# Last batch of a graph layer: transposed rows by planes instead of by TensorE, outputs in place

## Chip, cores, metric

One core of one Trainium2 chip. The time is the device time of one launch in microseconds (us), the median of the runs. The kernel is written by hand: every engine has its own instruction stream, and semaphores tie the streams together.

## What is computed

```python
h = relu(layernorm(x))                      # x: 8 x 1024 x 512
z_l, z_g, v = h @ W_lang.T, h @ W_grav.T, h @ W_V.T
zn  = z_l / norm(z_l)
A_l = max(zn @ zn.T, 0) * not_eye           # 1024 x 1024, symmetric
A_g = exp(-d2(z_g) / (2 sigma^2)) * not_eye # symmetric
K_l = (A_l * adj) / rowsum;  K_g = (A_g * adj) / rowsum
K   = w * K_l + (1 - w) * K_g
out = x + (K @ v) @ W_O.T                   # W_V and W_O are folded into one matrix
```

## The kernel before

There are B = 8 batches, and in each 1024 rows, cut into T = 8 row blocks of 128 (called rows 0 to 7 here). Products run as three float16 passes (high x high, high x low, low x high). A_l (m = L) and A_g (m = G) are symmetric, so that only the upper triangle is computed. It stands in `tri`.

A batch has these stages, each with its own order on every engine:

- **diag**, then the products **v** (TensorE, `v_piece`, two float16 parts made by ScalarE `high` and VectorE `low`).
- **off**: 20 pieces of the upper triangle (`off_pieces`, 56 tiles in all) through a ring of four PSUM banks (`ring_bank`); VectorE's `finish` frees a bank (L958). ScalarE's `exp_row` makes A_g of a row (L760). Before the first `finish`, a 1 MB row of norms must have come back through DRAM (`write_row`, `load_rows`, L454 and L459). VectorE masks rows 0 and 1 between the pieces (`MASK_AT`).
- **rows**: for each row i VectorE masks the L half and the G half with the adjacency (`mask`, L881 and L887 for the left part, L892 for the right), takes the degree (L898 to L901), ScalarE scales the L half (`scale_language`, L751), VectorE adds the halves (`combine`, L906), ScalarE and VectorE split the result K into high and low (`high_row` L737, `low_row` L911), SP's queue transposes both by DMA (`transposes`, L482), TensorE makes the product K @ v of the row (`aggregate`, L1217, 24 matmuls), VectorE adds x (L1026), and SP stores (`store`, L417).

The left part of row i, below the diagonal, is the transpose of column i of `tri`. There are two ways to get it. By **planes**: GpSimd copies the two 16-bit halves of the column into `plane` (`split_planes`, L590), one DMA transposes them (`transpose_planes`, L499), ScalarE puts the halves together (`merge_planes`, L746). **Raw**: TensorE transposes 128x128 float32 tiles into a PSUM bank (`raws`, L1040) and VectorE masks from there (L887). Batches 0 to 6 go by planes, and their rows stage lies beside the z products of the next batch. The last batch goes raw in all rows, with nothing beside its rows stage. There the order is written out in the loops over s at the end of `batch` on each engine: in step s VectorE masks row s+3, then does `low_row(s+2)`, `combine(s+3)`, and x for row s-1.

Three buffers hold the transposed K of a row (KN = 3), two hold K itself (`kn_of`), and the last batch has two product banks. SP works in order. In its loop of the last batch:

```python
lag = KN if last else 2
for s in range(T + lag):
    if s >= lag and last:
        store(b, s - lag)        # waits until VectorE has made the output
    ...
    if s < T:
        transposes(s)            # waits for k_hi, then for k_split
```

Of the kernel before, what the change touches and what calls it, by code (L numbers as in the profile page):

```python
# [50 lines left out]
def gnn_kernel(nc, x, adj, w_lang, w_grav, w_v, w_o, gate_logit, log_sigma, out):  # L51
# [31 lines left out]

    raw_pieces = []
    for i in range(1, T):
# [43 lines left out]
    RAW1_AT = 8  # L129
# [10 lines left out]
    assert HALF == 2 and ZT == 2 * T and T % HB == 0 and RAW1_AT < OFF  # L140
    assert (len(order(False)) - T + ZT) % PM == 0 and (KC, T) == (4, 8)

    with ExitStack() as ctx:
# [11 lines left out]
        product_banks = {False: [kv_bank] + raw_bank[::-1], True: [kv_bank, raw_bank[2]]}  # L155
# [65 lines left out]
        wo_loaded, wv_loaded = [sem(f"wo_loaded{i}") for i in range(KC)], [sem(f"wv_loaded{i}") for i in range(KC)]  # L221
        adj_loaded, adj_ready = [sem(f"adj_loaded{i}") for i in range(AB)], [sem(f"adj_ready{i}") for i in range(AB)]
# [10 lines left out]
        xr_loaded = [sem(f"xr_loaded{i}") for i in range(2)]  # L233
        stored = [sem(f"stored{i}") for i in range(2)]
# [34 lines left out]
        def adj_turn(b, i):  # L269

            return (b * T + i) % AB, (b * T + i) // AB + 1

# [60 lines left out]
        RAW4 = min(q for q, piece in enumerate(raw_pieces) if piece[1] == 4)  # L333

        def raw_at(q, last):


            if last and q >= RAW4:
                turn = q - RAW4
                return (ring_bank + raw_bank[0:2])[turn % (PM + 2)], None if turn < PM else RAW4 - 1 if turn < PM + 2 else q - PM - 2  # L340
            n = 2 if last else 3
            return raw_bank[q % n], q - n if q >= n else None
# [57 lines left out]
        def _(sp):  # L400
# [14 lines left out]
            def store(b, i):  # L415
                sp.wait_ge(out_ready, nth(T, b, i))
                sp.dma_start(out[b, i * P:(i + 1) * P, :], xr[:, i % 2, :]).then_inc(stored[i % 2], 16)  # L417
# [44 lines left out]
            def batch(b, last):  # L462
                if last:
                    write_row(b)
                    load_rows(b)
                if not last:
# [17 lines left out]
                def next_xr(i):  # L484

                    if i + 2 < T or not last:
                        sp.wait_ge(stored[i % 2], 16 * nth(T // 2, b, i // 2))
                        if i + 2 < T:
                            load_xr(b, i + 2)
                        else:  # L490
                            load_xr(b + 1, i + 2 - T)
# [10 lines left out]
                for i in range(AB, 2 * AB):  # L502
                    if not last:
                        transpose_planes(i - 1)
                    load_adj(b, i)
                lag = KN if last else 2
                for s in range(T + lag):

                    if s >= lag and last:
                        store(b, s - lag)  # L510
                    if last:
                        for i in {2: (4, 5), 3: (6,), 4: (7,)}.get(s, ()):
                            load_adj(b, i)
                    if s < T:
                        transposes(s)
# [17 lines left out]
        def _(pool):  # L533
# [46 lines left out]

            def split_planes(b, m, i):
# [12 lines left out]
            def batch(b, last):  # L594
# [10 lines left out]
                if not last:  # L605
                    for m in (L, G):
                        split_planes(b, m, 1)
                for i in range(AB, T if last else T + AB):
                    if not last and i < T:
                        for m in (L, G):  # L610
                            split_planes(b, m, i)
                    clear_diagonal(b, i)
# [7 lines left out]
        def _(act):  # L620
# [61 lines left out]
            def batch(b, last):  # L682
# [9 lines left out]
                for kind, k in order(last)[DG:]:  # L692
                    if kind == "v":
                        if k == COLT_AT[last]:
                            act.wait_ge(colT_full, nth(1, b, 0))
                            nc.scalar.activation(colT[:, :], colT_bank[0:2 * T, 0:P], ACT.Copy).then_inc(colT_ready, 1)
# [3 lines left out]
                        high("v", b, k, where["v", k][0])  # L700
                        if last and k == T - 1:
                            scale_language(b, 2)
# [4 lines left out]
                    if kind == "off" and k in MERGE_AT and not last:  # L707
# [8 lines left out]
                for s in range(T + 1):  # L716
# [3 lines left out]
                    if s + 2 < T and last:  # L720
                        high_row(b, last, s + 2)
# [47 lines left out]
        def _(dve):  # L769
# [99 lines left out]
            def mask(b, i, m, last):  # L869
# [4 lines left out]
                turn = adj_turn(b, i)  # L874
                if m == L:
                    dve.wait_ge(adj_ready[turn[0]], turn[1])
                row = adjm[:, turn[0], :]
                scalar, op = ((0.0, ALU.max), (1.0, ALU.min))[m]
                if i > 0 and not last:
# [3 lines left out]
                for piece, (pm, pi, j, n) in enumerate(raw_pieces):  # L883
                    if (pm, pi) == (m, i) and last:

                        dve.wait_ge(raw_full, piece + 1)
                        nc.vector.scalar_tensor_tensor(masked(m, i)[:, j * P:(j + n) * P], raw_at(piece, last)[0][:, 0:n * P], scalar,  # L887
# [25 lines left out]
            def batch(b, last):  # L913
# [51 lines left out]
                for kind, k in order(last)[DG + 3:]:  # L965
                    if kind == "v":
# [5 lines left out]
                        if k in late_v(last):  # L972
                            mask(b, 2, late_v(last)[k], last)
# [290 lines left out]
```

## Time and profile before

| | us |
|---|---|
| median of 3 runs | 1241.25 (1241.22 to 1242.71) |
| the profiled execution | 1241.47 |
| its span, first to last instruction | 1239.8 |
| TensorE busy in the span | 1227.7 (99%) |
| VectorE busy | 846.7 (68%) |
| ScalarE busy | 541.6 (44%) |
| GpSimd busy | 312.0 (25%) |
| granted TensorE clock | 1.000 |

The profile gives start times from the first instruction. The last batch takes the span from about 1118 us on. A row of the timeline is: start, length, engine, line, operation, what it writes and reads, count, and in brackets the idle time before it with what ended it. "PE" is TensorE, "DVE" VectorE, "ACT" ScalarE, "POOL" GpSimd, "SPq" the issuing of DMAs by SP.

### The profile page before, as it was taken

The numbers are of one execution on the slowest core, as the hardware profiler recorded it, in microseconds if no ns is written. First come the engines' busy times: TensorE is split into PE (matmuls) and PEld (weight loads), VectorE is DVE, ScalarE is ACT, GpSimd is POOL, SyncE is SP. The second block draws the span as 40 slices with busy tenths as digits, with TensorE's granted clock in tenths as the row PEclk, the third lists the DMA queues.
The fourth block names the chain that finished last, engine by engine and source line by source line (L and its number), as shares of the span: only waits on it lengthen the run. The fifth ranks groups of instructions, "written<-read, shape, count | busy, mean of one in ns | idle before, by whom it ended". The sixth has DMA issues, their size and how long they took to land.

```text
span 1239.8 us, 18925 instructions
## 1 busy us (share of the span) xinstructions
PE 1227.7 (99%) x7091; PEld 642.5 (52%) x7091; DVE 846.7 (68%) x2041; ACT 541.6 (44%) x705; POOL 312.0 (25%) x617
## 2 busy tenths in 40 slices
PE   8999999999999999999999999999999999999998
PEld 4565544655446554556446454464544655446653
DVE  5567876578756777467865677746876478764785
ACT  4434454344534445344462445524355344532331
POOL 3033231332404323042231413133231232402000
PEclk9999999999999999999999999999999999999999
DMA  7006488264973669544795448846478365971157
GB/s 288 2 1 141 94 193 194 85 155 108 194 174 100 144 116 211 154 124 95 148 208 158 120 86 174 197 122 131 100 185 189 94 146 111 199 182 61 52 113 193
DMA packets 337020, 171.72 MB, mean 139 GB/s; under 512 B 300960, under 2 KB 301088, under 8 KB 335904
## 3 DMA queue, kind: packets, MB, share of 16 engines
q1 hardware_dynamic: 336928, 170.51, 58.6%
q8 instruction: 56, 0.92, 0.3%
q14 instruction: 36, 0.29, 0.1%
HBM read 79.69 MB, written 16.84 MB: 78 GB/s over the span
## 4 chain that ended last, share of the span: by engine, by line
PE 94%; DMA 2%; DVE 1%; issue 1%; ACT 1%; SPq 0%; POOL 0%; POOLq 0%; DVEq 0%
PE bank L1053 66%; PE bank L1217 26%; PE bank L1040 2%; PE bank L1107 1%; DMA hT<-hn 1%; DMA adjm<-in_adj_dram 0%; DMA tri<-in_L_gnn_W_O_dram 0%; DMA row_dram<-colT 0%; DVE xr L1026 0%; DVE W L814 0%; SPq L412 0%; ACT W L680 0%; DVE hn L789 0%; DVE v L783 0%; DVE hT L783 0%
## 5 line engine op out<-in xcount | busy, mean ns | idle before, releaser
L1053 PE MATMUL bank<-zT 128*128 128x128 f16 (+3 forms) x2944 | 354.3, 282 | 0.2 <-DVE tri L958 0.2
L1053 PE MATMUL bank<-hT,W 128*128 128x512 f16 x1536 | 341.7, 379 | 0.7 <-issue 0.7
L1053 PEld LDWEIGHTS bank<-zT 128*128 128x128 f16 x2944 | 231.3, 98 | 124.3 <-DVE tri L958 1.3
L1217 PE MATMUL bank<-v,KT 128*128 128x512 f16 x1152 | 256.1, 379 | 0.0
L1053 PEld LDWEIGHTS bank<-hT,W 128*128 128x128 f16 x1536 | 149.9, 98 | 179.6 <-issue 1.5
L590 POOL COPY plane<-tri 128x256 uint16<-128x256 uint16 (+3 forms) x182 | 141.9, 816 | 243.1 <-DMA planeT<-plane 229.6
L1217 PEld LDWEIGHTS bank<-v,KT 128*128 128x128 f16 x1152 | 112.7, 98 | 135.2 <-DVE xr L1026 0.3
L751 ACT ACTIVATE mask_l<-mask_l,wr 128x1024 f32<-128x1024 f32 x64 | 73.5, 1148 | 224.8 <-DVE wr L901 224.8
L1053 PE MATMUL bank<-W,hT 128*128 128x512 f16 x768 | 169.8, 379 | 0.0
L783 DVE TENSOR_TENSOR zT<-bank,zT 128x512 f16<-128x512 f32 x128 | 87.4, 687 | 93.3 <-ACT zT L623 93.3
L906 DVE SCALAR_TENSOR_TENSOR mask_l<-mask_g,wr,mask_l 128x1024 f32<-128x1024 f32 x64 | 86.9, 1357 | 52.2 <-ACT mask_l L751 51.5
L1053 PEld LDWEIGHTS bank<-W,hT 128*128 128x128 f16 x768 | 75.1, 98 | 85.4
L575 POOL TENSOR_SCALAR_AFFINE_SELECT adjm<-adjm 128x128 f32<-128x128 f32 x64 | 26.6, 416 | 328.9 <-DMA adjm<-in_adj_dram 328.9
L623 ACT ACTIVATE zT<-bank 128x512 f16<-128x512 f32 x128 | 70.3, 582 | 88.6 <-PE bank L1053 88.6
L958 DVE SCALAR_TENSOR_TENSOR tri<-bank,col,rows 128x512 f32<-128x512 f32 (+3 forms) x160 | 90.8, 583 | 20.8 <-PE bank L1053 20.5
L760 ACT ACTIVATE tri<-tri,beta 128x1024 f32<-128x1024 f32 (+3 forms) x64 | 49.3, 771 | 89.2 <-DVE tri L958 89.1
L1026 DVE SCALAR_TENSOR_TENSOR xr<-bank,vun,xr 128x512 f32<-128x512 f32 x64 | 47.7, 746 | 58.6 <-PE bank L1217 50.9
L1217 PE MATMUL bank<-v,rows 128*128 128x512 f16 x384 | 85.5, 379 | 1.2 <-DVE xr L1026 1.2
L598 POOL TENSOR_TENSOR tri<-tri,mask_l 128x512 f32<-128x512 f32 x32 | 41.4, 1297 | 174.6 <-ACT mask_l L689 174.6
L746 ACT ACTIVATE mask_l<-planeT 128x256 uint16<-128x256 uint16 (+6 forms) x49 | 66.0, 1347 | 35.2 <-DMA planeT<-plane 35.1
L628 ACT ACTIVATE xl<-xl,ln 128x512 f32<-128x512 f32 x56 | 45.4, 810 | 74.3 <-POOL ln L562 74.2
L783 DVE TENSOR_TENSOR v<-bank,v 128x512 f16<-128x512 f32 x64 | 43.4, 687 | 42.4 <-ACT v L623 41.6
(101 smaller groups left out, 1100.9 us busy)
## 6 DMA issues: line engine op xcount, KB each, us to landing
adjm<-in_adj_dram SPq DMA_DIRECT2D x64, 512.0 KB, 3.8
xr<-in_x_dram SPq DMA_DIRECT2D x64, 256.0 KB, 3.0
out_dram<-xr SPq DMA_DIRECT2D x64, 256.0 KB, 2.5
xl<-in_x_dram SPq DMA_DIRECT2D x56, 256.0 KB, 4.0
rows<-row_dram SPq DMA_DIRECT2D x8, 1024.0 KB, 5.2
v<-in_x_dram SPq DMA_DIRECT2D x4, 512.0 KB, 9.6
tri<-in_L_gnn_W_O_dram SPq DMA_DIRECT2D x4, 256.0 KB, 3.5
tri<-in_L_gnn_W_V_dram SPq DMA_DIRECT2D x4, 256.0 KB, 5.1
```

What stands on the lines that cost most here:

```text
L590: ins = nc.gpsimd.tensor_copy(planes_of(plane, m, i)[:, :, j:j + n, :], words)
L623: nc.scalar.activation(split_target(kind, k, HI), split_source(kind, where), ACT.Copy).then_inc(hi_ready[kind], 1)
L628: nc.scalar.activation(t, t, ACT.Relu, bias=ln[:, i, 3:4], scale=ln[:, i, 1:2]).then_inc(h_ready, 1)
L746: nc.scalar.activation(halves(masked(m, i)[:, 0:i * P].bitcast(U16).rearrange("p (j f) -> p j f", j=i)), planes_of(planeT, m, i), ACT.Copy ...
L751: nc.scalar.activation(masked(L, i), masked(L, i), ACT.Copy, scale=wr[:, i % 2, L:L + 1]).then_inc(lscaled, 1)
L760: nc.scalar.activation(t, t, ACT.Exp, scale=beta[:, 0:1]).then_inc(exp_ready, 1)
L783: nc.vector.tensor_tensor(split_target(kind, k, LO), split_source(kind, where), split_target(kind, k, HI), ALU.subtract).then_inc(lo_ready ...
L906: nc.vector.scalar_tensor_tensor(masked(L, i), masked(G, i), wr[:, i % 2, G:G + 1], masked(L, i), ALU.mult, ALU.add).then_inc(k_ready, 1)
L958: return nc.vector.scalar_tensor_tensor(tri_at(m, i, j, n), src, col[:, m, i:i + 1], rows[:, m, j * P:(j + n) * P], op, op)
L1026: nc.vector.scalar_tensor_tensor(xr[:, i % 2, :], product_bank(i, last)[:, :], vun[:, 0:1], xr[:, i % 2, :], ALU.mult, ALU.add).then_inc(o ...
L1053: last = nc.tensor.matmul(dst, lhs(pl), rhs(pr), start=at == 0, stop=at == n - 1)
L1217: last = nc.tensor.matmul(product_bank(i, last_batch)[:, :], KT_of[i % KN][:, pl, j, :], v[:, pr, j, :], start=at == 0, stop=at == T * len ...
```

## The change

Only the last batch changes. Rows 1 to 4 go by planes, as in the other batches, and rows 5 to 7 stay raw, over the four ring banks. Four product banks instead of two. One v product more comes after the off pieces (five instead of four). Adjacency rows 4 to 7 are loaded right after the norms into the dead weights W0 and W1, and x rows 2 to 7 into `xl` and `hn`, where the outputs are made in place. VectorE masks one row further ahead (s+4 in step s), and `low_row(s+3)` now stands between the two masks of row s+4. In SP's loop `transposes(s)` now stands ahead of `store(s - 3)`.

```diff
-    V_LATE = 4
+    RAW_FROM = 5
+    V_LATE = 5
-    COLT_AT = {False: 5, True: 3}
+    COLT_AT = {False: ("v", 5), True: ("off", 0)}
-        return 3 if last else 2
-    def late_v(last):
-        return {T - V_LATE: L, T - V_LATE + 1: G} if last else {}
+        return 4 if last else 2
+    LATE_MASK = {4: (2, L), 5: (2, G)}
+    LATE_MERGE = {4: ((L, 3),), 6: ((G, 3),), 7: ((L, 4), (G, 4))}
+    RAWS_BEFORE = {1: ((L, 5), (G, 5)), 3: ((L, 6), (G, 6)), 4: ((L, 7), (G, 7))}
...
-        product_banks = {False: [kv_bank] + raw_bank[::-1], True: [kv_bank, raw_bank[2]]}
+        product_banks = {last: [kv_bank] + raw_bank[::-1] for last in (False, True)}
...
+        def adj_row(b, i):
+            if b == B - 1 and i >= 2 * AB:
+                held = W[(i - 2 * AB) // 2][:, i % 2, :, :].rearrange("p c d -> p (c d)").bitcast(F32)
+                return held[:, :], adj_cleared, i - 2 * AB + 1
+            n, turn = adj_turn(b, i)
+            return adjm[:, n, :], adj_ready[n], turn
+        def out_row(b, i):
+            if b < B - 1 or i < 2:
+                return xr[:, i % 2, :]
+            return xl[:, i - 2, :] if i - 2 < XL else hn[:, i - 2 - XL, :].bitcast(F32)
...
+        def raw_at(q):
+            return ring_bank[q % PM], q - PM if q >= PM else None
...   SP
                 if last:
                     write_row(b)
                     load_rows(b)
+                    for i in range(2 * AB, T):
+                        sp.dma_start(adj_row(b, i)[0], adj[i * P:(i + 1) * P, :]).then_inc(adj_held[i - 2 * AB], 16)
+                    for i in range(2, T):
+                        sp.dma_start(out_row(b, i), x[b, i * P:(i + 1) * P, :]).then_inc(xr_held[i - 2], 16)
...
                 for i in range(AB, 2 * AB):
-                    if not last:
-                        transpose_planes(i - 1)
+                    transpose_planes(i - 1)
                     load_adj(b, i)
                 for s in range(T + lag):
+                    if last and KN <= s < T:
+                        sp.wait_ge(kv_full, nth(T, b, s - KN))
+                    if s < T:
+                        transposes(s)
                     if s >= lag and last:
                         store(b, s - lag)
-                    if last:
-                        for i in {2: (4, 5), 3: (6,), 4: (7,)}.get(s, ()):
-                            load_adj(b, i)
-                    if s < T:
-                        transposes(s)
...
-                    if not last and s + 3 < T:
+                    if s + 3 < (RAW_FROM if last else T):
                         transpose_planes(s + 3)
-                    if s >= lag:
+                    if s >= lag and not last:
                         next_xr(s - lag)
...   GpSimd
+                if last:
+                    for i in range(2 * AB, T):
+                        clear_held(i)
+                for m in (L, G):
+                    split_planes(b, m, 1)
...   ScalarE
                         if last and k == T - 1:
-                            scale_language(b, 2)
+                            high_row(b, last, 2)
+                            scale_language(b, 3)
+                        if last:
+                            for m, i in LATE_MERGE.get(k, ()):
+                                merge_planes(b, m, i)
...
-                    if s + 2 < T and last:
-                        high_row(b, last, s + 2)
+                    if s + 3 < T and last:
+                        high_row(b, last, s + 3)
...   VectorE
                         if last and k == T - 1:
                             combine(b, 2)
+                            mask(b, 3, L, last)
+                            low_row(b, 2)
+                            mask(b, 3, G, last)
+                            combine(b, 3)
...
                         if s + ahead < T:
                             mask(b, s + ahead, L, last)
+                        if s + 3 < T and last:
+                            low_row(b, s + 3)
                         if s + ahead < T and last:
                             mask(b, s + ahead, G, last)
-                        if s + 2 < T and last:
-                            low_row(b, s + 2)
                         if s + ahead < T and last:
                             combine(b, s + ahead)
...   TensorE
                     if s > 0:
+                        if last_batch:
+                            for m, i in RAWS_BEFORE.get(s - 1, ()):
+                                raws(m, i)
                         aggregate(s - 1)
```

VectorE, the step of row 6 in the last batch. Before (`rows<-mask_l,rows` is `low_row(5)`, L906 is `combine(6)`, the last row is x for output row 2):

```order
1562 L887 SCALAR_TENSOR_TENSOR mask_l,part<-bank0,adjm 128x512 [waits raw_full,adj_ready0,k_split]
1563 L887 SCALAR_TENSOR_TENSOR mask_l,part<-bank1,adjm 128x256 [waits raw_full]
1564 L892 SCALAR_TENSOR_TENSOR mask_l,part<-tri,adjm 128x256
1565 L887 SCALAR_TENSOR_TENSOR mask_g,part<-bank2,adjm 128x512 [waits raw_full]
...
1571 L901 TENSOR_TENSOR wr<-deg,wk 128x2 [waits vec_step]
1572 L911 TENSOR_TENSOR rows<-mask_l,rows 128x1024 [waits k_hi]
1573 L906 SCALAR_TENSOR_TENSOR mask_l<-mask_g,wr,mask_l 128x1024 [waits lscaled]
1574 L1026 SCALAR_TENSOR_TENSOR xr<-bank7,vun,xr 128x512 [waits xr_loaded0,kv_full]
```

and with the change (the last row is now x for output row 1):

```order
1561 L909 SCALAR_TENSOR_TENSOR mask_l,part<-bank0,W1 128x512 [waits raw_full,adj_cleared,k_split]
1562 L909 SCALAR_TENSOR_TENSOR mask_l,part<-bank1,W1 128x256 [waits raw_full]
1563 L914 SCALAR_TENSOR_TENSOR mask_l,part<-tri,W1 128x256
1564 L933 TENSOR_TENSOR rows<-mask_l,rows 128x1024 [waits k_hi]
1565 L909 SCALAR_TENSOR_TENSOR mask_g,part<-bank2,W1 128x512 [waits raw_full]
...
1571 L923 TENSOR_TENSOR wr<-deg,wk 128x2 [waits vec_step]
1572 L928 SCALAR_TENSOR_TENSOR mask_l<-mask_g,wr,mask_l 128x1024 [waits lscaled]
1573 L1055 SCALAR_TENSOR_TENSOR xr<-bank6,vun,xr 128x512 [waits xr_loaded1,kv_full]
```

The split of row 5 moved from behind the degree, ahead of `combine`, to between the two masks; and the output row that closes the step is one lower.

SP's queue, from the transposes of row 5 on. Before (`rows<-rows` is row 5, `KT<-kn` row 6, the last `KT<-rows` row 7; `out_0_dram` are the stores of rows 2, 3 and 4):

```order
444 L417 DMA out_0_dram<-xr 128x512 [waits out_ready]
445 L482 DMA_TRANSPOSE rows<-rows 128x8x128 [waits k_hi]
446 L482 DMA_TRANSPOSE rows<-rows 128x8x128 [waits k_split]
447 L406 DMA xr<-in_x_dram 128x512 [waits stored0]
448 L417 DMA out_0_dram<-xr 128x512 [waits out_ready]
449 L482 DMA_TRANSPOSE KT<-kn 128x8x128 [waits k_hi]
450 L482 DMA_TRANSPOSE KT<-kn 128x8x128 [waits k_split]
451 L406 DMA xr<-in_x_dram 128x512 [waits stored1]
452 L417 DMA out_0_dram<-xr 128x512 [waits out_ready]
453 L482 DMA_TRANSPOSE KT<-rows 128x8x128 [waits k_hi]
```

and with the change (stores of rows 1, 2 and 3):

```order
447 L426 DMA out_0_dram<-xr 128x512 [waits out_ready]
448 L495 DMA_TRANSPOSE rows<-rows 128x8x128 [waits kv_full,k_hi]
449 L495 DMA_TRANSPOSE rows<-rows 128x8x128 [waits k_split]
450 L426 DMA out_0_dram<-xl 128x512 [waits out_ready]
451 L495 DMA_TRANSPOSE KT<-kn 128x8x128 [waits kv_full,k_hi]
452 L495 DMA_TRANSPOSE KT<-kn 128x8x128 [waits k_split]
453 L426 DMA out_0_dram<-xl 128x512 [waits out_ready]
454 L495 DMA_TRANSPOSE KT<-rows 128x8x128 [waits kv_full,k_hi]
```

The transposes of row i stood behind the store of row i-3, and stand behind that of row i-4 now.

## Rows read from the trace of the kernel before

**Rows 1.** The page's busy times, and busy time in one stretch.
```profile
PE 1227.7 (99%) x7091; PEld 642.5 (52%) x7091; DVE 846.7 (68%) x2041; ACT 541.6 (44%) x705; POOL 312.0 (25%) x617
...
1185.50:1236.50 51.00, 47.84 (x243) 24.06 (x241) 36.19 (x93) 13.72 (x13) 2.15 (x4) 1.00 0.70 169
```

**Rows 2.** Chain that ended last, in order of time: start, us, what.
```profile
1220.73 15.73 PE bank L1217 x72
...
1236.48 0.75 DVE xr L1026
```

**Rows 3.** Timeline of TensorE, last batch.
```profile
1135.46 2.75 PE L1053 MATMUL bank<-W,hT 128*128 128x512 f16 x12
...
1138.05 19.63 PE L1053 MATMUL bank<-zT 128*128 128x512 f16 x108
...
1174.71 1.46 PE L1053 MATMUL bank<-W,hT 128*128 128x512 f16 x6
...
1185.51 0.82 PE L1040 MATMUL bank<-ident,tri 128*128 128x128 f32 x6
...
1193.19 1.25 PE L1040 MATMUL bank<-ident,tri 128*128 128x128 f32 x10
...
1194.29 5.34 PE L1217 MATMUL bank<-v,KT 128*128 128x512 f16 x24
...
1225.92 10.52 PE L1217 MATMUL bank<-v,KT 128*128 128x512 f16 x48
```

**Rows 4.** Timeline of VectorE, last batch, from combine of row 2.
```profile
1187.37 1.28 DVE L906 SCALAR_TENSOR_TENSOR mask_l<-mask_g,wr,mask_l 128x1024 f32<-128x1024 f32 x1 [0.35 <-ACT mask_l L751]
...
1207.47 0.69 DVE L887 SCALAR_TENSOR_TENSOR mask_l<-bank,adjm 128x512 f32<-128x512 f32 x1
...
1210.20 0.16 DVE L898 TENSOR_REDUCE deg<-part 128x2 f32<-128x6 f32 x1
...
1212.17 1.28 DVE L906 SCALAR_TENSOR_TENSOR mask_l<-mask_g,wr,mask_l 128x1024 f32<-128x1024 f32 x1
1213.37 0.74 DVE L1026 SCALAR_TENSOR_TENSOR xr<-bank,vun,xr 128x512 f32<-128x512 f32 x1
1214.03 0.68 DVE L887 SCALAR_TENSOR_TENSOR mask_l<-bank,adjm 128x512 f32<-128x512 f32 x1
```

**Rows 5.** Timeline of batch 6, whose rows go by planes.
```profile
1075.15 1.22 DVE L911 TENSOR_TENSOR kn<-mask_l,kn 128x1024 f16<-128x1024 f32 x1
...
1076.28 0.82 DVE L881 SCALAR_TENSOR_TENSOR mask_g<-mask_g,adjm 128x640 f32<-128x640 f32 x1
...
1077.62 0.16 DVE L898 TENSOR_REDUCE deg<-part 128x2 f32<-128x6 f32 x1
...
1079.59 1.28 DVE L906 SCALAR_TENSOR_TENSOR mask_l<-mask_g,wr,mask_l 128x1024 f32<-128x1024 f32 x1 [1.22 <-ACT mask_l L751]
...
1060.09 1.32 ACT L746 ACTIVATE mask_g<-planeT 128x1024 uint16<-128x1024 uint16 x1
```

**Rows 6.** Timeline of SP, last batch; then the page's median landing for K.
```profile
1214.14 0.34 SPq L417 DMA_DIRECT2D out_dram<-xr  x1
1214.60 2.66 SPq L482 DMA_TRANSPOSE rows<-rows  x2
...
KT<-kn SPq DMA_TRANSPOSE x48, 3.3
```

**Rows 7.** The norms' way back, and DMA in that stretch.
```profile
1138.42 0.33 SPq L459 DMA_DIRECT2D rows<-row_dram  x1
1143.17 0.35 DVE L958 SCALAR_TENSOR_TENSOR tri<-tri,col,rows 128x128 f32<-128x128 f32 x1 [3.60 <-DMA rows<-row_dram]
...
1140.00:1142.00 2.00, 2.00 (x13) 1.13 (x12) 0.00 (x0) 0.00 (x0) 0.00 (x0) 1.00 0.96 393
```

**Rows 8.** The program's start: a wait of TensorE, and the granted clock there.
```profile
PE bank L1040 <- DMA tri<-in_L_gnn_W_O_dram: 3.7, 1, 3.7
...
0.00:4.00 4.00, 0.29 (x2) 0.32 (x3) 0.00 (x0) 1.28 (x1) 0.88 (x11) 1.00 0.47 145
```

More of the change, by code:

```diff
@@ L81, in ends_row @@
         return k == OFF - 1 or off_pieces[k + 1][1] != off_pieces[k][1]
+    RAW_FROM = 5
     raw_pieces = []
-    for i in range(1, T):
+    for i in range(RAW_FROM, T):
         for m in (L, G):
@@ L127, in gnn_kernel @@
     ROW_WRITE = 2
-    RAW1_AT = 8
     MASK_AT = {5: (0, L), 7: (0, G), 9: (1, L), 11: (1, G)}
@@ L221, in gnn_kernel @@
         wo_loaded, wv_loaded = [sem(f"wo_loaded{i}") for i in range(KC)], [sem(f"wv_loaded{i}") for i in range(KC)]
+        adj_held, adj_cleared = [sem(f"adj_held{i}") for i in range(T - 2 * AB)], sem("adj_cleared")
         adj_loaded, adj_ready = [sem(f"adj_loaded{i}") for i in range(AB)], [sem(f"adj_ready{i}") for i in range(AB)]
@@ L233, in gnn_kernel @@
         xr_loaded = [sem(f"xr_loaded{i}") for i in range(2)]
+        xr_held = [sem(f"xr_held{i}") for i in range(T - 2)]
         stored = [sem(f"stored{i}") for i in range(2)]
@@ L484, in next_xr @@
                 def next_xr(i):
[L486 to L491, printed above, removed]
+                    sp.wait_ge(stored[i % 2], 16 * nth(T // 2, b, i // 2))
+                    load_xr(b + (i + 2) // T, (i + 2) % T)
                 def transpose_planes(i):
@@ L604, in batch @@
                         layernorm(b + 1, i)
[L605 to L609, printed above, removed]
+                if last:
[3 more added lines that the diff above has]
+                    split_planes(b, m, 1)
+                for i in range(AB, RAW_FROM if last else T + AB):
+                    if i < T:
                         for m in (L, G):
                             split_planes(b, m, i)
-                    clear_diagonal(b, i)
+                    if not last or i < 2 * AB:
+                        clear_diagonal(b, i)
             for b in range(B - 1):
@@ L700, in batch @@
                         high("v", b, k, where["v", k][0])
+                        if last and k == T - 2:
+                            scale_language(b, 2)
                         if last and k == T - 1:
-                            scale_language(b, 2)
+                            high_row(b, last, 2)
[3 more added lines that the diff above has]
+                                merge_planes(b, m, i)
                     if kind == "h":
@@ L706, in batch @@
                         exp_row(b, off_pieces[k][1])
-                    if kind == "off" and k in MERGE_AT and not last:
+                    if kind == "off" and k in MERGE_AT:
                         merge_planes(b, *MERGE_AT[k])
@@ L873, in mask @@
                     dve.wait_ge(k_split, nth(T, b, i - 3))
-                turn = adj_turn(b, i)
+                row, cleared, count = adj_row(b, i)
                 if m == L:
-                    dve.wait_ge(adj_ready[turn[0]], turn[1])
-                row = adjm[:, turn[0], :]
+                    dve.wait_ge(cleared, count)
                 scalar, op = ((0.0, ALU.max), (1.0, ALU.min))[m]
-                if i > 0 and not last:
+                if i > 0 and not (last and i >= RAW_FROM):
                     dve.wait_ge(merged[m], nth(T - 1, b, i - 1))
@@ L971, in batch @@
                         low("v", b, k, where["v", k][0])
-                        if k in late_v(last):
-                            mask(b, 2, late_v(last)[k], last)
+                        if last and k in LATE_MASK:
+                            mask(b, *LATE_MASK[k], last)
                         if last and k == T - 1:
                             combine(b, 2)
+                            mask(b, 3, L, last)
+                            low_row(b, 2)
+                            mask(b, 3, G, last)
+                            combine(b, 3)
                     if kind == "off":
@@ L1024, in batch @@
                         dve.wait_ge(kv_full, nth(T, b, i))
-                        dve.wait_ge(xr_loaded[i % 2], 16 * nth(T // 2, b, i // 2))
-                        nc.vector.scalar_tensor_tensor(xr[:, i % 2, :], product_bank(i, last)[:, :], vun[:, 0:1], xr[:, i % 2, :],
+                        if last and i >= 2:
+                            dve.wait_ge(xr_held[i - 2], 16)
+                        else:
+                            dve.wait_ge(xr_loaded[i % 2], 16 * nth(T // 2, b, i // 2))
+                        nc.vector.scalar_tensor_tensor(out_row(b, i), product_bank(i, last)[:, :], vun[:, 0:1], out_row(b, i),
                                                        ALU.mult, ALU.add).then_inc(out_ready, 1)
@@ L1142, in raws @@
                         if (pm, pi) == (m, i):
-                            raw, before = raw_at(piece, last_batch)
+                            raw, before = raw_at(piece)
                             if before is not None:
@@ L1210, in aggregate @@
                         pe.wait_ge(out_ready, nth(T, b, i - turns))
-                    if i == 0 and not last_batch:
+                    if i == 0:
                         pe.wait_ge(lo_ready["v"], nth(T, b, T - 1))
```

38 lines of the change are left out of this document (12 added, 26 removed).

## Prediction

> **What bounds the kernel now.** The page first: TensorE is busy 99% of the span, at full clock [rows 1]. So nearly everything is TensorE's own work, and a change of the last batch can give back only TensorE's work or idle time there. The stretch from the last v product to the last matmul (1185.5 to 1236.5) is 51.0 us with TensorE busy for 47.8: 3.2 us idle [rows 1]. The chain of waits says where it ends: the last store comes from the product of row 7, TensorE runs 15.7 us through the products of rows 5, 6 and 7 without a stop, and before those it waited for VectorE's output row, which frees one of only two product banks [rows 2]. Third the timeline: VectorE in that stretch is in step with TensorE, one row in 6.56 us (1207.47 to 1214.03) [rows 4], against 5.18 us for a product plus 1.1 to 1.5 for raw transposes [rows 3]. Both engines are near the bound, so whatever is added to VectorE's chain matters here.
>
> I set t = 0 at the start of `combine(2)` on VectorE, since from there on its order is one chain of five rows; before the change that is 1187.37 [rows 4].
>
> **Up to t = 0: TensorE decides, and gains 0.9 us.** The off pieces start at 1135.46 instead of 1138.05, because one v product goes behind them [rows 3]. They took 1138.05 to 1174.71, of which about 0.4 was the four raw transposes of row 1: 36.2 us, so they end at 1171.7. The v products took 1174.71 to 1185.51, less 0.6 for the ten raw transposes of row 2: 2.56 each, five make 12.8, end 1184.5, and visible to ScalarE 0.2 later. On ScalarE the scaling of row 2 and the merge of row 3 stand ahead of the last v: degree of row 2 done at about 1182.9, scale 1.1, merge 1.0, so that it takes v7 at 1185.1, 0.6, then VectorE 0.65. The first product starts at 1186.45 instead of 1188.01 (six raw transposes and a wait gone), and t = 0 is at 1186.4.
>
> Hidden here: the planes of rows 1 to 4 (GpSimd is busy 25% [rows 1] and all but idle in the last batch; row 1's merge is wanted at 1155.9) and the ten loads behind the norms. These are 3.67 MB. At the 393 GB/s at which the norms' 1 MB came [rows 7] they are 9.3 us: landed at about 1152, the first plane behind them at about 1154.5. That is early enough, since TensorE would stop only if row 1's mask came after 1161. The norms themselves are wanted at 1144.1 and were used at 1143.17 [rows 7]. Bounds for their delay by the loads behind them: 0 if they keep their turn, and 9 us if all 4.7 MB share the queue (12.0 us from 1140). At the program's start, with megabytes issued behind them, the first weights were there after a wait of 3.7 us [rows 8], so that early transfers seem to keep their turn: I take 0.
>
> The Trainium skill, "DMA: Bandwidth & Descriptors", section "Queues, rings and completion order", has descriptors consumed in ring order on each DMA engine. By it the delay is 0, and by sharing, against which it speaks, it would be 9 us.
>
> **VectorE's chain from t = 0.** The pieces, start to start:
> - `combine` 1.20 (1212.17 to 1213.37), x for an output row 0.66 (1213.37 to 1214.03) [rows 4].
> - both masks of a raw row up to the degree 2.73 (1207.47 to 1210.20) [rows 4]; of a merged row 1.22 + 1.34 = 2.56 (the G half is 1076.28 to 1077.62; the L half ends without the last 0.12) [rows 5].
> - degree to `combine` 1.97, in both orders: 1210.20 to 1212.17 with `low_row` inside it [rows 4], 1077.62 to 1079.59 with 1.22 us of idle time inside it [rows 5]. **This is the point of the prediction.** VectorE must wait there for ScalarE's scaling. Before, `low_row` filled that wait and cost nothing; in batch 6 it stands between the masks and costs 1.13 (1075.15 to 1076.28) [rows 5]. The change takes the order of batch 6.
>
> A row was 2.73 + 1.97 + 1.20 + 0.66 = 6.56. It becomes 6.56 + 1.13 = 7.69.
>
> Sum: combine(2) 1.20. Row 3: 2.56 + 1.13 + 1.97 + 1.20 = 6.86, at 8.06. Row 4 the same, 6.86, and 1.10 more: on ScalarE the scaling of row 3 (from 5.66), the merges of row 4's L and G (1.24 and 1.32, [rows 5]) stand ahead of `high_row(3)`, which so ends at 10.4 where VectorE wants it at 9.3; at 16.02. Row 5: 2.73 + 1.13 + 1.97 + 1.20 = 7.03, at 23.05, where output row 0 starts. Rows 6 and 7 are 7.69 each: output row 1 starts at 30.7, **output row 2 at 38.4**.
>
> **SP's queue turns that into TensorE's wait.** Transposes of row 6 stand behind the store of row 2, which waits for output row 2. K of row 6 is split at about 33.8, but nothing is issued before 38.4 + 0.77 (output made, 1213.37 to 1214.14) + 0.46 (store, to 1214.60) [rows 4, 6]. Then the high part is issued in 1.30 (half of 2.66), and the low part lands 3.3 after its issue [rows 6]. Together 5.83: from the start of an output row to the K that is queued behind it. So K of row 4 lands at 28.9, row 5 at 36.5, **row 6 at 44.2**. Row 7 (issued at 42.7) lands at 47.3.
>
> TensorE: products 0 to 3 at 5.18 are 20.7, 36 raw transposes at 0.11 (ten in 1.10, 1193.19 to 1194.29, [rows 3]) are 4.0, and it stops twice, together 2.8, before the raw transposes of rows 6 and 7, for the ring banks that the G masks of rows 5 and 6 free (at 19.4 and 27.1). That makes 27.5, where it waits for the K of row 4. Then product 4 at 28.9, product 5 at 36.5, product 6 at 44.2, product 7 at 49.4, end 54.6, each but the last held by K. The four product banks give nothing: output row 2 is made at 39.1, earlier than row 6's K lands.
>
> End: 1186.4 + 54.6 = 1241.0, against 1236.45 (1225.92 + 10.52) [rows 3]. Behind it the same x, store and landing as before. **+4.5 us.** All that was saved (20 raw transposes, 2.2 us, the two-bank wait, the loads of adjacency and x in the tail) is in this sum and gone in waits. The profiled execution, 1241.47, would be 1246.0; the median of the runs lies 0.2 below it, at 1241.25, so that I say 1245.75.
>
> **Rivals.**
> - *TensorE stays the bound, faster.* If K always came in time, the tail is 1186.45 + 8 x 5.18 + 4.0 for 36 raw transposes = 1231.9: 4.5 us faster, 1236.8. For it: fewer raws, no loads in the tail, four banks. Against it: row 6's K would have to come 9 us earlier. It decides on SP's queue: not slower than before if output row 2 starts by t = 33.8 instead of 38.4. 12%.
> - *About the same.* The extra 1.13 per row and the ScalarE delay are there, but 2 to 4 us of the sum are not: transposes that land sooner with nothing else in the queues, the first rows of the chain further ahead than I have them. 1242.0. 13%.
> - *The ten loads hold up the norms or the first planes.* TensorE stops in the off pieces, up to 9 us, on top of what I forecast or in part instead of it: 1250. For it: 3.7 MB at once; against it the start of the program. 6%.
> - *The clock falls in TensorE's new waits*, up to 2.5 us each. A product at half clock would be 10.4 instead of 5.18: 1251. Against it: TensorE waited 3.7 us at the start and the granted clock stayed 1.00 [rows 8]. 3%.
> - *The order isn't what I read*, so that the stores don't hold the transposes: then K of row 6 lands at 33.8 + 3.3 = 37.1, product 6 waits for output row 2 (39.1, the bank), row 7's K lands at 40.7 + 3.3 = 44.0, and product 7 ends at 49.5, or 1235.9: 0.5 us before the old end. I count it to the second rival.
>
> The Trainium skill, "TensorE: Matmul & The Clock Gate", section "What's actually happening", has the clock drop to 1.2 GHz when the engine has been idle. By it the clock rival would come true with waits long enough. The wait in rows 8 does not show it.
>
> **Numbers.** The forecast, slower by 4.5 us, has 66%, its own range 1243.8 to 1248. About 0.2% (2.5 us) is what a measurement of this kernel can tell from no change. Faster 0.12, same 0.14 (the second rival and the near edge of the forecast), slower 0.74. The range from 1240 leaves the faster case out, and reaches to 1250 for the unknown delay by the loads.
>
> **What would show it.** Right: in the last batch `low_row` lies between the masks with VectorE idle for 1.2 us before each `combine`; rows 5 to 7 come in 7.0 to 7.7 us; SP's transposes of rows 5 and 6 are issued right behind a store; TensorE idles some 9 us in the last 50, before products 3 to 6; the first product starts near 1186.4. Wrong: products 4 to 7 without a gap, or K landing well before 44, or a stop of TensorE between 1144 and 1171.

## The result and the profile after

The changed kernel takes 1246.69 us, the median of five runs (1245.76 to 1250.31), against 1241.25 before: a ratio of 1.0047 (95% interval 1.0035 to 1.0058), 5.4 us slower. 4.5 was forecast.

The profiled execution is the slowest of the five, 1250.31, with a span of 1248.6. It has to be split before it is read. The transpose of the norms (L1040 before, L1069 after), the last thing ahead of the off pieces, starts at 1137.83 in it and in the first trace of before at 1135.35. Up to there both kernels run the same instructions, so I put 2.5 of the 8.8 us down to drift ahead of the changed part (how much of it is chance is taken up with the last experiment). I take that start as the mark in all that follows. From it to the last output row (the x instruction of row 7) before takes 101.13, and the changed kernel 107.47.

Timeline of TensorE in the changed kernel, from the mark on (start, length, instruction, and the idle time before it):

```profile
1137.83 0.28 PE L1069 MATMUL bank<-ident,col 128*16 128x128 f32 x1
...
1189.04 5.35 PE L1241 MATMUL bank<-v,KT 128*128 128x512 f16 x24 [1.54 <-DVE v L806]
...
1207.95 0.87 PE L1069 MATMUL bank<-ident,tri 128*128 128x128 f32 x6 [1.46 <-DVE mask_g L909]
...
1215.64 0.98 PE L1069 MATMUL bank<-ident,tri 128*128 128x128 f32 x7 [0.87 <-DVE mask_g L909]
...
1217.67 5.34 PE L1241 MATMUL bank<-v,KT 128*128 128x512 f16 x24 [1.05 <-DMA KT<-kn]
...
1225.46 5.34 PE L1241 MATMUL bank<-v,rows 128*128 128x512 f16 x24 [2.44 <-DMA rows<-rows]
...
1233.05 12.21 PE L1241 MATMUL bank<-v,KT 128*128 128x512 f16 x48 [2.26 <-DMA KT<-kn]
```

Before, the products of rows 5 to 7 ran without a stop [rows 2]. Now products 4, 5 and 6 each wait for a transfer of K. The last two products also take 12.21, where the same 48 matmuls took 10.52 [rows 3].

VectorE and SP in the same stretch. L928 is `combine` (rows 2, 3, 4 and 7), L933 `low_row` (rows 3 and 6), L909 the first part of the G mask of row 7, L1055 the x of output row 2:

```profile
1188.89 1.28 DVE L928 SCALAR_TENSOR_TENSOR mask_l<-mask_g,wr,mask_l 128x1024 f32<-128x1024 f32 x1
...
1195.76 1.28 DVE L928 SCALAR_TENSOR_TENSOR mask_l<-mask_g,wr,mask_l 128x1024 f32<-128x1024 f32 x1 [1.22 <-ACT mask_l L774]
...
1199.11 1.23 DVE L933 TENSOR_TENSOR rows<-mask_l,rows 128x1024 f16<-128x1024 f32 x1 [0.69 <-ACT rows L760]
...
1203.57 1.28 DVE L928 SCALAR_TENSOR_TENSOR mask_l<-mask_g,wr,mask_l 128x1024 f32<-128x1024 f32 x1 [1.22 <-ACT mask_l L774]
...
1221.44 1.22 DVE L933 TENSOR_TENSOR kn<-mask_l,kn 128x1024 f16<-128x1024 f32 x1
1222.58 0.69 DVE L909 SCALAR_TENSOR_TENSOR mask_g<-bank,W 128x512 f32<-128x512 f32 x1
...
1225.97 1.28 DVE L928 SCALAR_TENSOR_TENSOR mask_l<-mask_g,wr,mask_l 128x1024 f32<-128x1024 f32 x1 [1.22 <-ACT mask_l L774]
1227.17 0.75 DVE L1055 SCALAR_TENSOR_TENSOR xl<-bank,vun,xl 128x512 f32<-128x512 f32 x1
...
1227.94 0.34 SPq L426 DMA_DIRECT2D out_dram<-xl  x1
...
1228.40 2.66 SPq L495 DMA_TRANSPOSE KT<-kn  x2
```

`low_row(6)` ends at 1222.7, and its transposes are issued at 1228.40, right behind the store of output row 2. From row 3 on VectorE idles 1.22 ahead of every `combine`, as it did in batch 6 [rows 5].

Busy time, granted clock (third number from the end), DMA share and GB/s in three stretches of the last products:

```profile
1233.00:1236.00 3.00, 2.95 (x10) 1.12 (x11) 0.00 (x0) 0.00 (x0) 0.00 (x0) 0.66 1.07 225
1236.00:1240.00 4.00, 4.00 (x17) 1.73 (x16) 0.00 (x0) 0.00 (x0) 0.00 (x0) 0.83 0.26 98
1240.00:1245.30 5.30, 5.26 (x25) 2.17 (x23) 0.76 (x2) 0.00 (x0) 0.00 (x0) 1.00 0.13 49
```

Behind the waits for K TensorE ran part of the time at its lower level (1.2 GHz), which cost 1.7 us here. So the 8.8 us of the trace are 2.5 ahead of the mark, 1.7 of clock, and 4.65 that are left of the longer waits (9.6 us from the last v product on, 3.1 before) once the work that the change saves is taken off.

Beside the forecast, in us from the start of `combine(2)`:

| | forecast | trace |
|---|---|---|
| combine(2) starts after the mark | 51.05 | 51.06 |
| output row 0 starts | 23.05 | 22.90 |
| output row 2 starts | 38.4 | 38.28 |
| product 4 starts | 28.9 | 28.78 |
| product 5 starts | 36.5 | 36.57 |
| product 6 starts | 44.2 | 44.16 |
| product 7 ends | 54.6 | 56.37 |

### The profile page after: what moved, and what is told of

It is laid out like the page before. It is cut to its first block, busy times and chain, and to the rows that moved or that the text cites. A ratio compares the mean times of both kernels' runs of the same rounds, so it can differ in the third digit from the quotient of the medians.

```text
span 1248.6 us, 18912 instructions
## 1 busy us (share of the span) xinstructions
PE 1227.9 (98%) x7071; PEld 640.0 (51%) x7071; DVE 852.3 (68%) x2041; ACT 547.1 (44%) x713; POOL 317.7 (25%) x625
## 4 chain that ended last, share of the span: by engine, by line
PE 88%; DVE 4%; DMA 4%; ACT 2%; SPq 1%; issue 1%; POOL 0%; DVEq 0%; ACTq 0%
PE bank L1082 61%; PE bank L1241 24%; DMA hT<-hn 2%; PE bank L1069 2%; DMA row_dram<-colT 1%; PE bank L1136 1%; SPq L421 1%; DVE hn L812 0%; ACT mask_l L774 0%; DMA tri<-in_L_gnn_W_O_dram 0%; DVE tri L980 0%; ACT v L640 0%; DVE v L806 0%; DVE kn L933 0%; DVE mask_g L914 0%
## 5 line engine op out<-in xcount | busy, mean ns | idle before, releaser
L604 POOL COPY plane<-tri 128x256 uint16<-128x256 uint16 (+3 forms) x190 | 148.9, 820 | 249.7 <-DMA planeT<-plane 236.4
L928 DVE SCALAR_TENSOR_TENSOR mask_l<-mask_g,wr,mask_l 128x1024 f32<-128x1024 f32 x64 | 88.1, 1376 | 57.5 <-ACT mask_l L774 57.2
L769 ACT ACTIVATE mask_l<-planeT 128x256 uint16<-128x256 uint16 (+6 forms) x53 | 69.6, 1314 | 39.8 <-DMA planeT<-plane 39.8
L1055 DVE SCALAR_TENSOR_TENSOR xr<-bank,vun,xr 128x512 f32<-128x512 f32 x58 | 43.2, 745 | 44.6 <-PE bank L1241 42.5
```

The lines of the kernel that those rows point to most:

```text
L604: ins = nc.gpsimd.tensor_copy(planes_of(plane, m, i)[:, :, j:j + n, :], words)
L769: nc.scalar.activation(halves(masked(m, i)[:, 0:i * P].bitcast(U16).rearrange("p (j f) -> p j f", j=i)), planes_of(planeT, m, i), ACT.Copy ...
L928: nc.vector.scalar_tensor_tensor(masked(L, i), masked(G, i), wr[:, i % 2, G:G + 1], masked(L, i), ALU.mult, ALU.add).then_inc(k_ready, 1)
L1055: nc.vector.scalar_tensor_tensor(out_row(b, i), product_bank(i, last)[:, :], vun[:, 0:1], out_row(b, i), ALU.mult, ALU.add).then_inc(out_r ...
```

## The experiments

Ten kernels, on three chips, each against the kernel before on its own chip. There the median of the kernel before was 1242.4 to 1242.9 instead of 1241.25. The times in the expectations start from 1241.25, so they are to be read 1.2 to 1.6 higher, and across chips only differences and ratios count. "Tail" is the time from the mark to the last output row in the kernel's own trace. The kernel before is unedited in one of them and the changed kernel in another.

### Stores one step later

```diff
-                lag = KN if last else 2
+                lag = KN + 1 if last else 2
```

> The changed kernel, but the last batch's stores come one step later in SP's queue, so that the transposes of row i stand behind the store of row i-5, not i-4. If SP's queue turns VectorE's chain into TensorE's wait (my theory): VectorE's rows stay at 7.7 us and output row 2 still starts 38.3 after combine(2), but the K of row 6 lands at about 37 instead of 44.2; product 6 then starts when its bank is free, at 39.2, product 7 at about 44.5, end 49.7: 5 us less than the changed kernel, 1.5 more if the lower clock in the last products goes too, so 1240.5 (1239.5 to 1242). If VectorE's own pace decides and the queue does not: no difference, 1246.7. If the lower clock is the cause: 1.7 us less at most, 1245.

Measured: 1242.3, ratio 0.9998 (0.9989 to 1.0007), tail 100.72. The changed kernel's tail is 107.47, or 105.8 with full clock.

Timelines of TensorE (products 5 to 7), VectorE (`combine(2)`, output row 2) and SP (transposes of row 6, store of row 2):

```profile
1220.11 5.34 PE L1241 MATMUL bank<-v,rows 128*128 128x512 f16 x24
1226.45 10.53 PE L1241 MATMUL bank<-v,KT 128*128 128x512 f16 x48 [0.99 <-DVE xl L1055]
...
1187.36 1.27 DVE L928 SCALAR_TENSOR_TENSOR mask_l<-mask_g,wr,mask_l 128x1024 f32<-128x1024 f32 x1
...
1225.64 0.74 DVE L1055 SCALAR_TENSOR_TENSOR xl<-bank,vun,xl 128x512 f32<-128x512 f32 x1
...
1219.21 3.25 SPq L495 DMA_TRANSPOSE KT<-kn  x2
1226.42 0.34 SPq L426 DMA_DIRECT2D out_dram<-xl  x1
```

VectorE's chain is as slow as before (output row 2 at 38.28 after `combine(2)`), and yet products 4 and 5 no longer wait, and product 6 starts 39.09 after `combine(2)` instead of 44.16, now held by its bank. Moving the stores is worth 5.1 us at full clock, and the lower clock went with it. The theory of the queue holds; that VectorE's pace alone decides is out. The places are those that the prediction's rival on the order gave for stores that hold nothing up: product 6 at 39.1, end of product 7 at 49.5 (49.6 here).

### low_row behind the degree

```diff
-                        if s + 3 < T and last:
-                            low_row(b, s + 3)
                         if s + ahead < T and last:
                             mask(b, s + ahead, G, last)
+                        if s + 3 < T and last:
+                            low_row(b, s + 3)
```

and the same for `low_row(b, 2)` ahead of the loop.

> The changed kernel, but low_row(s+3) stands behind the degree of row s+4, ahead of combine, as it did before the change; SP's queue as changed. Theory (low_row between the masks costs 1.13 per row, and filled ScalarE's scaling before): rows 6 and 7 come in 6.56 instead of 7.69, output row 2 starts at 31.7 instead of 38.3 (five times 1.13 and the 1.0 of the merges), K of row 6 lands at 37.5, products end at 47.9 instead of 54.6, at full clock: 6.7 us less plus the clock's 1.5, so 1239.2 (1238 to 1240.5). If the place of low_row doesn't matter: 1246.7.

Measured: 1241.22, ratio 0.9986 (0.9977 to 0.9995), tail 99.36.

```profile
1211.00 1.28 DVE L928 SCALAR_TENSOR_TENSOR mask_l<-mask_g,wr,mask_l 128x1024 f32<-128x1024 f32 x1
...
1217.55 1.28 DVE L928 SCALAR_TENSOR_TENSOR mask_l<-mask_g,wr,mask_l 128x1024 f32<-128x1024 f32 x1
1218.75 0.74 DVE L1055 SCALAR_TENSOR_TENSOR xl<-bank,vun,xl 128x512 f32<-128x512 f32 x1
...
1224.65 10.52 PE L1241 MATMUL bank<-v,KT 128*128 128x512 f16 x48 [1.19 <-DMA KT<-kn]
```

A row takes 6.55 (7.69 in the changed kernel), no idle time stands ahead of `combine`, and output row 2 starts 31.84 after `combine(2)` (1186.91). K still comes behind the stores: products 5 and 6 wait 1.1 and 1.2. The tail is 8.1 us shorter than 107.47, where 6.7 and 1.5 for the clock were expected. Against 105.8 it is 6.4: by itself this edit brings more than the stores.

### Both

> Both edits together. Theory: no K is late and no bank is, TensorE goes through products and raw transposes without a stop from the first product on, end at 45.4 after combine(2), 1236.7 (1235.8 to 1238), faster than the kernel before by 4.6. If something else holds TensorE there (raw banks, the loads' neighbours, the output rows): not under 1239.

Measured: 1239.02, ratio 0.9969 (0.9959 to 0.9979), tail 96.78.

```profile
1188.48 5.35 PE L1241 MATMUL bank<-v,KT 128*128 128x512 f16 x24 [1.53 <-DVE v L806]
...
1213.14 5.34 PE L1241 MATMUL bank<-v,KT 128*128 128x512 f16 x24
1218.32 5.34 PE L1241 MATMUL bank<-v,rows 128*128 128x512 f16 x24
1223.50 10.52 PE L1241 MATMUL bank<-v,KT 128*128 128x512 f16 x48
```

No row of TensorE shows idle time behind the start of the first product. The tail is 4.35 shorter than before (4.6 expected), the time 3.4. Both edits together take 9.0 us off the full-clock tail of 105.8. That is less than the sum of 5.1 and 6.4: TensorE has no wait left to lose. What the change was to give is there once its two new delays are gone.

### ScalarE's merge behind high_row(3)

```diff
-    LATE_MERGE = {4: ((L, 3),), 6: ((G, 3),), 7: ((L, 4), (G, 4))}
+    LATE_MERGE = {4: ((L, 3),), 6: ((G, 3),), 7: ((L, 4),)}
...
                     if s + 3 < T and last:
                         high_row(b, last, s + 3)
+                    if s == 0 and last:
+                        merge_planes(b, G, 4)
```

> The changed kernel, but ScalarE merges the G half of row 4 behind high_row(3) instead of ahead of it. Theory: low_row(3) on VectorE waits 0.7 to 1.1 us less, everything behind it comes 1.0 earlier, the product of row 7 too: 1245.7, a difference at the edge of what can be told in the time, but to be read in the trace (mask L of row 5 at 14.9 after combine(2) instead of 15.9). If the wait for ScalarE is hidden: 1246.7 and 15.9.

Measured: 1247.01, ratio 1.0032 (1.0020 to 1.0044). The time does not tell it from the changed kernel, which was run again on another chip (ratio 1.0042, 1.0027 to 1.0057, below). The trace does (`combine(4)` and products 6 and 7; `combine(2)` starts at 1187.47):

```profile
1201.37 1.28 DVE L930 SCALAR_TENSOR_TENSOR mask_l<-mask_g,wr,mask_l 128x1024 f32<-128x1024 f32 x1 [1.22 <-ACT mask_l L776]
...
1230.87 10.52 PE L1243 MATMUL bank<-v,KT 128*128 128x512 f16 x48 [2.29 <-DMA KT<-kn]
```

`combine(4)` starts 13.90 after `combine(2)` instead of 14.68, and product 6 at 43.40 instead of 44.16. So the wait for ScalarE is real, and moving this one merge takes 0.8 out of it. In the changed kernel's trace the two merges cost 0.95: from `combine(3)` to `combine(4)` it is 7.81 (1195.76 to 1203.57) instead of the 6.86 of a row without them. 1.10 was forecast.

### Ten loads ahead of the norms

```diff
                     write_row(b)
-                    load_rows(b)
                     for i in range(2 * AB, T):
...
+                    load_rows(b)
```

> The changed kernel with the ten early loads issued ahead of the norms' return instead of behind it. It tests what the ten loads could cost where the prediction took 0. If transfers keep their turn in the queue: the norms are issued 3 us later and then wait for 3.7 MB at 393 GB/s, are used 6.6 us later than in the changed kernel, TensorE stops for about 6 us at the fifth off piece, and the time is 1253 (1251.5 to 1254). If transfers share: 4 us later, 1250.5. If TensorE hides it: 1246.7.

Measured: 1258.43, ratio 1.0126 (1.0103 to 1.0150), tail 117.55.

```profile
1138.80 2.91 SPq L475 DMA_DIRECT2D W<-in_adj_dram  x4
...
1145.39 0.46 SPq L468 DMA_DIRECT2D rows<-row_dram  x1
...
1154.82 0.35 DVE L980 SCALAR_TENSOR_TENSOR tri<-tri,col,rows 128x128 f32<-128x128 f32 x1 [15.89 <-DMA rows<-row_dram]
...
1155.89 29.99 PE L1082 MATMUL bank<-zT 128*128 128x512 f16 x192 [9.09 <-DVE tri L980]
```

The same norms in the changed kernel, where the loads stand behind them (first leg, second leg, first use):

```profile
1138.82 0.33 SPq L463 DMA_DIRECT2D row_dram<-colT  x1
1140.96 0.33 SPq L468 DMA_DIRECT2D rows<-row_dram  x1
...
1145.83 0.35 DVE L980 SCALAR_TENSOR_TENSOR tri<-tri,col,rows 128x128 f32<-128x128 f32 x1 [6.52 <-DMA rows<-row_dram]
```

The norms were used 9.4 later after the mark than in the changed kernel (17.38 against 8.00), where I had expected 6.6. I had the size wrong: I had let the loads start while the norms' first leg was in flight and counted only their bytes. All 4.7 MB had to pass, and at 390 GB/s that is 12.1 us: about 1141.2 to 1153.3, the stretch in which this trace shows the DMA busy. This run does not tell a queue that keeps its turn from one that shares: the norms are the largest of the eleven transfers and the last one issued, so in either case all the bytes pass before they are in, and my 4 us for sharing was too little. What speaks against sharing is the changed kernel. With 3.7 MB issued right behind them, the norms were used 7.01 after the first leg's issue, against 6.83 before. The Trainium skill ("DMA: Bandwidth & Descriptors", "Queues, rings and completion order") has descriptors consumed in ring order on each DMA engine, and those 7.01 agree with it.

The tail is 11.7 longer than in the changed kernel again (105.84). The 2.3 us beyond the norms' 9.4 are TensorE's clock: 0.53 on the mean between 1150 and 1160, around the wait of 9.09.

### Two product banks

```diff
-        product_banks = {last: [kv_bank] + raw_bank[::-1] for last in (False, True)}
+        product_banks = {False: [kv_bank] + raw_bank[::-1], True: [kv_bank, raw_bank[2]]}
```

> The changed kernel with two product banks in the last batch, as before the change. With outputs made one row later, product 2 must wait for output row 0 (23.7 after combine(2) instead of 11.5), the raw transposes of row 6 stand behind it and VectorE waits for them, and so on for row 7: products end at about 71 instead of 55, time 1263 (1259 to 1267). If the four banks give nothing, as the prediction put it: 1246.7.

Measured: 1270.3, ratio 1.0222 (1.0200 to 1.0244), tail 130.07.

```profile
1208.43 0.74 DVE L1055 SCALAR_TENSOR_TENSOR xr<-bank,vun,xr 128x512 f32<-128x512 f32 x1
...
1209.23 7.86 PE L1241 MATMUL bank<-v,rows 128*128 128x512 f16 x24 [11.95 <-DVE xr L1055]
...
1225.52 8.25 PE L1241 MATMUL bank<-v,KT 128*128 128x512 f16 x24 [7.11 <-DVE xr L1055]
...
1242.18 6.76 PE L1241 MATMUL bank<-v,KT 128*128 128x512 f16 x24 [6.89 <-DVE xl L1055]
```

Product 2 waits 11.95 for output row 0 and starts 23.71 after `combine(2)` (at 1185.52), where 23.7 was expected. The four banks are what makes it possible to mask a row further ahead; the prediction's sentence that they give nothing was wrong. Of the 7 us beyond what I expected, the products of 7.86, 8.25 and 6.76 instead of 5.34 are 6.9: the clock again, after long waits.

### Both edits, and the head of the rows stage

To both edits this adds, on ScalarE, `merge_planes(b, G, 3)` behind the last v instead of ahead of it, and on TensorE:

```diff
-    RAWS_BEFORE = {1: ((L, 5), (G, 5)), 3: ((L, 6), (G, 6)), 4: ((L, 7), (G, 7))}
+    RAWS_BEFORE = {0: ((L, 5),), 1: ((G, 5),), 3: ((L, 6), (G, 6)), 4: ((L, 7), (G, 7))}
...
+                            if s == 1:
+                                pe.wait_ge(lo_ready["v"], nth(T, b, 5))
                             for m, i in RAWS_BEFORE.get(s - 1, ()):
```

> The kernel with both edits (stores one step later, low_row behind the degree), and at the start of the rows stage ScalarE takes the last v product ahead of the merge of row 3's G half, and TensorE makes the raw transposes of row 5's L half while it waits for the last v. Theory: TensorE's wait ahead of the first product, 1.5, shrinks by 0.35, and 0.55 of transposes move into it: 0.9 less than with both edits alone (1239.0), so 1238.1 (1237.3 to 1239). If the plane of row 4 now comes late: not under 1239.

Measured: 1237.79, ratio 0.9964 (0.9950 to 0.9977), tail 96.12.

```profile
1185.90 0.71 PE L1070 MATMUL bank<-ident,tri 128*128 128x128 f32 x5
...
1187.48 5.35 PE L1242 MATMUL bank<-v,KT 128*128 128x512 f16 x24 [0.87 <-DVE v L807]
```

The wait ahead of the first product is 0.87 instead of 1.53, and the tail 0.66 shorter than with both edits alone (0.9 expected). It is the fastest version here, 5.1 us under the kernel before; its lead over the version with both edits is in the trace, the intervals of the two overlap.

### The changed kernel again

> The changed kernel once more, unedited, on the same chip as the others: 1246.7 (1245.8 to 1248). For the clock and for the batches ahead of the last, which all these kernels share with the kernel before: if the lower clock follows from TensorE's waits for K it shows again, 0.998 or 0.999; if the batches ahead drift by chance, the start of the off pieces lies elsewhere than at 1137.9.

Measured: 1247.0, ratio 1.0042 (1.0027 to 1.0057); mark at 1134.87, tail 105.84.

```profile
1214.79 7.03 PE L1241 MATMUL bank<-v,KT 128*128 128x512 f16 x24 [1.09 <-DMA KT<-kn]
1222.54 5.34 PE L1241 MATMUL bank<-v,rows 128*128 128x512 f16 x24 [0.72 <-DMA rows<-rows]
1230.15 10.52 PE L1241 MATMUL bank<-v,KT 128*128 128x512 f16 x48 [2.28 <-DMA KT<-kn]
```

The lower clock came again, but fell on product 4 (7.03 instead of 5.34). Product 5 has to wait for K anyway (0.72 instead of 2.44), and the loss was hidden. So what the clock costs in these two traces is 0 or 1.7 us, by where it falls. The mark is 3 us earlier than in the first trace. The medians are 4.1 us apart on this chip (1242.89 for the kernel before), 5.4 on the first.

### The old kernel with low_row between the masks

```diff
+                        if s + 2 < T and last:
+                            low_row(b, s + 2)
                         if s + ahead < T and last:
                             mask(b, s + ahead, G, last)
-                        if s + 2 < T and last:
-                            low_row(b, s + 2)
```

> The kernel before, with one thing of the change: low_row(s+2) stands between the two masks of row s+3. Theory (behind the degree it fills ScalarE's scaling, between the masks it costs 1.13 a row): rows 4 to 7 come 1.13 later each, the output row that frees the bank for product 5 comes about 5.6 later, and nothing else gives way: 1246.8 (1245.5 to 1248), TensorE's waits before products 3 to 5 grow by as much. If the cost is only in the new kernel's queue order: 1241.3 to 1242.5, as before.

Measured: 1249.89, ratio 1.0060 (1.0048 to 1.0072), tail 108.48, or 7.35 more than before.

```profile
1186.26 1.28 DVE L906 SCALAR_TENSOR_TENSOR mask_l<-mask_g,wr,mask_l 128x1024 f32<-128x1024 f32 x1 [0.34 <-ACT mask_l L751]
...
1223.28 1.28 DVE L906 SCALAR_TENSOR_TENSOR mask_l<-mask_g,wr,mask_l 128x1024 f32<-128x1024 f32 x1 [1.22 <-ACT mask_l L751]
...
1225.28 7.04 PE L1217 MATMUL bank<-v,rows 128*128 128x512 f16 x24 [2.33 <-DVE xr L1026]
```

and `combine(7)` in the kernel before:

```profile
1218.72 1.28 DVE L906 SCALAR_TENSOR_TENSOR mask_l<-mask_g,wr,mask_l 128x1024 f32<-128x1024 f32 x1
```

`combine(7)` starts 37.02 after `combine(2)` instead of 31.35 (1187.37 in [rows 4], to 1218.72): 5.67, five times 1.13. The other 1.7 is product 5 at 7.04 instead of 5.35, the clock, here on the path, and it makes the time longer than the expected 1248. One moved instruction cost the old kernel at least as much as the whole change did: by the tails 7.35 against 4.7 or 6.3, by the ratios the intervals overlap.

### The kernel before again

> The kernel before, unedited: 1241.3 to 1242.5, and a second trace of it. It shows how far the start of the off pieces drifts by chance (1135.5 in the first trace, 1137.9 and 1135.0 in two of the changed kernel) while the last batch from there to its end stays at 101.1.

Measured: 1242.04, ratio 1.0003 (0.9993 to 1.0013), mark at 1135.75, tail 101.14. The tail repeats to 0.01 us. The marks in the three traces with before's first seven batches are 1134.2 to 1135.8, in the nine with the change's 1134.5 to 1137.8. Two traces of one kernel, the changed one, are 3 us apart, so that much is chance. But the three have a mean of 1135.1 and the nine one of 1136.3, so a shift of up to about 1 us by the change is not excluded.

## Why the prediction was right

The time, 1246.69, lies 0.9 us above the forecast. By its steps:

1. **Up to combine(2), 0.9 us gained.** Right to 0.1 us, in part by luck. I counted four and ten raw transposes for rows 1 and 2, where the trace of before has two (at 1157.52) and four (two each at 1177.30 and 1180.11), and so had the v products end 0.4 us too early. ScalarE hid it: it took the last v only behind its scaling and merge, at 1187.69 in the changed kernel, within 0.1 of the forecast.
2. **VectorE's chain.** Right: `low_row` costs 1.13 a row between the masks and nothing behind the degree, shown both ways (undone in the new kernel, made in the old one). The one term that was mis-sized is ScalarE's merges: 1.10 forecast, 0.95 in the trace, and 0.8 of it goes with one merge moved.
3. **SP's queue holds K behind the stores.** Right: with VectorE's chain unchanged, moving the stores brings 5.1 us. With the queue unchanged, `low_row` moved back brings 6.4, and both bring 9.0. It takes the late output row and the store ahead of the transposes together.
4. **The loads and planes are hidden.** Right: 0.2 us later norms, no stop of TensorE between the mark and the first product that shows. The bound of 9 us for the other case was about what the loads cost when they do stand ahead (9.4): both are the time that all 4.7 MB take.
5. **"The four product banks give nothing."** Wrong as a step, though it did not touch the sum. I compared the bank's time with K's at product 6 only. Without them the change's order costs 23.3 us more (1270.3 against 1247.0 on one chip).
6. **The clock.** I gave 3% and a price of 5.2. This rival came true in its mechanism, in both traces of the changed kernel, at a third of the price: a product took 7.0 instead of 5.3 in one, two products 12.2 instead of 10.5 in the other. So 3% was too low. The start of the program, on which I had rested it, has a single wait with little work around it (TensorE busy for 0.29 of 4 us), and proved no guide. The Trainium skill ("TensorE: Matmul & The Clock Gate", "What's actually happening") has the clock fall to 1.2 GHz when the engine has been idle. In direction the traces agree, with a granted clock of 0.66 behind the waits for K. But each of these waits was 2.4 us or less, shorter than the 3.7 us at the start that left it at 1.00.

At full clock the changed kernel's tail is 4.7 longer than before, where 4.5 was forecast. The rest of the 0.9 may be the clock (0 to 1.7 in a run) or drift ahead of the mark, and the times alone don't tell which. The rival that TensorE stays the bound came true only with both edits in: their tail of 96.78 is 4.35 shorter than before, where the rival had 4.5.

## What to carry to other kernels

When a step is moved to start the next thing earlier, look at which idle time it filled where it stood: `low_row` was free only because VectorE had to wait for ScalarE's scaling anyway. In a queue that works in order, a store that waits for its data holds every transfer behind it, so whenever the producer runs a row further ahead, the stores have to move back by a row as well. Split a trace at a mark that both kernels share before comparing ends, since the batches ahead may drift by more than the effect.

## What the runs showed of the hardware

- The granted clock fell behind short waits, and not behind all of them. In the changed kernel again, waits of 1.46 and 0.87 within the raw rows' transposes and 1.09 ahead of product 4 were followed by a product of 7.03; with the merge moved, so were waits of 0.69, 0.87 and 1.08. In the first trace of the changed kernel nearly the same waits (1.46, 0.87, 1.05) were followed by a product of 5.34, and the lower clock came only behind 2.44 and 2.26 more. In the kernel with the later stores, waits of 1.46, 0.87 and 0.99, the last ahead of product 6, cost nothing. A wait of 11.95 was followed by a product of 7.86. What tells these cases apart was not tried.
- In the changed kernel SP's queue gets 4.7 MB in eleven transfers. The first, the norms' 1 MB, is not held up by the ten behind it (7.01 against 6.83), and the DMA moves 387 to 418 GB/s from 1144 to 1154. The first plane, issued at 1151.99 while they were still moving, landed after 3.4 us. With the ten loads ahead of the norms it was issued into an idle queue and landed after 2.4.
